# Context attention: values of two chunks per turn, shift in f16, split of the keys on GpSimd, later copy of the sums

### Which function is being tuned?

```python
def _L0_xattn_ref(q, k, v, W_q, W_k, W_v, W_o, b_o):   # q: x (32, 56, 128); k = v: ctx (32, 1500, 128)
    qh = jnp.einsum('bsd,hdk->bhsk', q, W_q)
    kh = jnp.einsum('bsd,hdk->bhsk', k, W_k)
    vh = jnp.einsum('bsd,hdk->bhsk', v, W_v)
    scores = jnp.einsum('bhqk,bhsk->bhqs', qh, kh) * inv_sqrt_dk
    attn = jax.nn.softmax(scores, axis=-1)
    ctx = jnp.einsum('bhqs,bhsk->bhqk', attn, vh)
    ctx = ctx.transpose(0, 2, 1, 3).reshape(b, s, h * d_k)
    return ctx @ W_o.T + b_o
```

### Which lines change?

The weighted values are issued after every odd chunk, for the two chunks that lie two and three back; the last two chunks of a sequence are thus issued in the next step, after its chunk 1. Softmax weights get four buffers instead of three. VectorE copies the finished sums out of PSUM not at the step's start but ahead of its sixth reduction. The row maxima are written in f16 and turned against an f16 identity, so that the shift's products are f16. ScalarE copies each third of the keys to SBUF in f32; GpSimd makes both f16 parts from that copy in two operations, where ScalarE made the high part and VectorE the low one straight from PSUM.

```diff
+    P_SLOTS = 4
+    TAIL = 2
...
+        keys_f32 = sb("c0_keys_f32", [128, SK])
+        one = sb("c0_one", [128, 1])
...
-        P = sb("c0_P", [CHUNK, 3, GROUPS, GC])
+        P = sb("c0_P", [CHUNK, P_SLOTS, GROUPS, GC])
...
-        top = sb("c0_top", [PT, 8])
+        top = sb("c0_top", [PT, 8], F16)
+        ident_f16 = sb("c0_ident_f16", [128, 128], F16)
...
-                    units.wait_read(sp, s, i, ("K", 2))
+                    sp.wait_ge(k_split, units.count("K", 2, s, i))
...
             fills = (*((Kst[v][96:97, :, :], 1.0) for v in range(SLOTS)), (V3[:, :, :, :, 24:R], 0.0),
-                     (V1[:, :, :, :, 8:R], 0.0), (V3[:, :, :, :, 24:25], 1.0), (V1[:, :, :, :, 24:25], 1.0))
+                     (one[:], 1.0), (V1[:, :, :, :, 8:R], 0.0), (V3[:, :, :, :, 24:25], 1.0), (V1[:, :, :, :, 24:25], 1.0))
             for n, (where, value) in enumerate(fills):
                 wait_pos(pool, filled, n)
                 nc.gpsimd.memset(where, value).then_inc(filled, 1)
+
+            def step(s, u, i):
+                h = u % 2
+                if isinstance(s, int) and s == -3:
+                    pool.wait_ge(filled, FILLS)
+                if not units.has("K", s):
+                    return
+                for k in range(3):
+                    part = slice(THIRD * k, THIRD * (k + 1))
+                    units.wait_read(pool, s, i, ("K", k))
+                    if k == 0 and has(s, -1, B):
+                        wait_stacked(pool, s, h, 1)
+                    nc.gpsimd.tensor_tensor(k_hi[:, 1 - h, part], keys_f32[:, part],
+                                            one[:].to_broadcast([128, THIRD]), ALU.mult).then_inc(k_hi_made, 1)
+                    pool.wait_ge(k_hi_made, units.count("K", k, s, i))
+                    nc.gpsimd.tensor_tensor(k_lo[:, 1 - h, part], keys_f32[:, part], k_hi[:, 1 - h, part],
+                                            ALU.subtract).then_inc(k_split, 1)
+
+            in_steps(pool, *steps, step)
...
                     mm = nc.tensor.matmul(ring[units.bank(h, unit)][96:128, PT * t:PT * (t + 1)],
                                           top[:, 4 * k + t:4 * k + t + 1].to_broadcast([PT, 32]),
-                                          core.ident[0:PT, 0:PT], start=True, stop=True)
+                                          ident_f16[0:PT, 0:PT], start=True, stop=True)
...
                 for c in range(CHUNKS):
                     if has(s, 0, B):
                         scores(s, u, i, c)
-                        if c > 0:
-                            weighted_values(s, u, i, c - 1)
                     for kind, k in Units.CHUNK_UNITS[u % 2][c]:
                         if units.has(kind, s):
                             make[kind](s, u, i, k)
-                if has(s, 0, B):
-                    weighted_values(s, u, i, CHUNKS - 1)
+                    if c % TAIL == TAIL - 1:
+                        for back in range(TAIL, 0, -1):
+                            at = c + 1 - TAIL - back
+                            if at >= 0 and has(s, 0, B):
+                                weighted_values(s, u, i, at)
+                            if at < 0 and has(s, 1, B + 1):
+                                weighted_values(s - 1, (u - 1) % SLOTS, i, at + CHUNKS)
...
-                if has(s, 1, B + 1):
-
+
+                def move_sums():
                     dve.wait_ge(av_done, CHUNKS * s)
                     if h == 1:
                         wait_pos(dve, heads_made, i)
                     nc.vector.tensor_copy(sums[:, :, 1 - h, :], psO[:, :, 0:S]).then_inc(o_moved, 1)
+
                 for c in range(CHUNKS):
+                    if c == 2 * TAIL - 1 and isinstance(s, int) and s >= B - 2:
+                        move_sums()
                     for kind, k in Units.CHUNK_UNITS[h][c]:
                         if not units.has(kind, s):
                             continue
+                        if (kind, k) == ("max", 2 * TAIL + 1) and has(s, 1, B - 2):
+                            move_sums()
                         unit = (kind, k)
                         bank = ring[units.bank(h, unit)]
-                        if kind == "K":
-                            dve.wait_ge(k_hi_made, units.count("K", k, s, i))
-                            at = slice(THIRD * k, THIRD * (k + 1))
-                            nc.vector.tensor_tensor(k_lo[:, 1 - h, at], bank[:, 0:THIRD], k_hi[:, 1 - h, at],
-                                                    ALU.subtract).then_inc(read["K"], 1)
-                        elif kind == "max":
+                        if kind == "max":
...
+            nc.scalar.copy(ident_f16[:], core.ident[:]).then_inc(ident_made, 1)
...
             def move_keys(s, u, i, k):
                 h, unit = u % 2, ("K", k)
                 units.wait_ready(act, s, i, unit)
-                if k == 0 and has(s, -1, B):
-                    wait_stacked(act, s, h, 1)
-                nc.scalar.copy(k_hi[:, 1 - h, THIRD * k:THIRD * (k + 1)],
-                               ring[units.bank(h, unit)][:, 0:THIRD]).then_inc(k_hi_made, 1)
+                if has(s, -2, B):
+                    act.wait_ge(k_split, units.count("K", k, s - 1, i))
+                nc.scalar.copy(keys_f32[:, THIRD * k:THIRD * (k + 1)],
+                               ring[units.bank(h, unit)][:, 0:THIRD]).then_inc(read["K"], 1)
...
-                        wait_pos(act, av_done, n - 2)
-                        nc.scalar.activation(P[:, c % 3, :, :].rearrange("p (a g) n -> p a (g n)", a=2),
+                        wait_pos(act, av_done, n - P_SLOTS + 1)
+                        nc.scalar.activation(P[:, c % P_SLOTS, :, :].rearrange("p (a g) n -> p a (g n)", a=2),
                                              psE[0:CHUNK, c % 2, :, 0:2 * GC], ACT.Exp,
                                              scale=HEAD_SCALE).then_inc(p_ready, 1)
```

More of the change, by code:

```diff
@@ L616, in context_attention @@
         rden_made = sem("c0_rden_made")
-        k_hi_made, top_made = sem("c0_k_hi_made"), sem("c0_top_made")
+        k_hi_made, k_split, top_made, ident_made = (sem(f"c0_{n}") for n in (
+            "k_hi_made", "k_split", "top_made", "ident_made"))
         e_ready, p_ready, av_done, o_moved, heads_made = (sem(f"c0_{n}") for n in (
@@ L624, in context_attention @@
         STACK_DMAS = 6 * GROUPS
-        FILLS = SLOTS + 4
+        FILLS = SLOTS + 5
         steps = (-3, B + 1, 4, B - 4, 4)
@@ L719, in shift @@
                     pe.wait_ge(top_made, s + 2)
+                    if isinstance(s, int) and s == -1:
+                        pe.wait_ge(ident_made, 1)
                 units.wait_free(pe, s, h, i, unit)
@@ L762, in weighted_values @@
                 for g in range(GROUPS):
-                    nc.tensor.matmul(psO[R * g:R * g + R, 0:3, 0:S], V3[:, h, c, g, :], P[:, c % 3, g, 0:3 * S],
+                    nc.tensor.matmul(psO[R * g:R * g + R, 0:3, 0:S], V3[:, h, c, g, :], P[:, c % P_SLOTS, g, 0:3 * S],
                                      start=(c == 0), stop=(c == CHUNKS - 1), skip_group_check=True)
                 for g in range(GROUPS):
-                    mm = nc.tensor.matmul(psO[R * g:R * g + R, 3, 0:S], V1[:, h, c, g, :], P[:, c % 3, g, 3 * S:4 * S],
+                    mm = nc.tensor.matmul(psO[R * g:R * g + R, 3, 0:S], V1[:, h, c, g, :],
+                                          P[:, c % P_SLOTS, g, 3 * S:4 * S],
                                           start=False, stop=(c == CHUNKS - 1), skip_group_check=True)
```

### What does the profiler show before the change?

How to read it: one execution, slowest core, us unless ns; L and a number is a source line. 1 busy time by engine, 2 the same in 40 slices (tenths; PEclk the granted TensorE clock), 3 DMA queues, 4 the chain that set the end, 5 groups by cost and what they waited for, 6 DMA issues and landing times. The chain is left out here.

```text
span 1949.4 us, 42821 instructions
## 1 busy us (share of the span) xinstructions
PE 1683.7 (86%) x15946; PEld 1193.7 (61%) x15946; DVE 1056.2 (54%) x2322; ACT 865.1 (44%) x1408; POOL 173.4 (9%) x123
## 2 busy tenths in 40 slices
PE   6994899989999999999997799799677765778997
PEld 2661477767767676767775577466444443547886
DVE  3554777767777676767773566555322221353223
ACT  1443366656656565656665422333232222363431
POOL 4524000000000000000000200243000000020000
PEclk9995899999999999999998799899788777869999
DMA  3002233333223332323310100000455556120000
GB/s 90 1 0 94 67 86 82 84 88 84 72 69 84 87 86 62 83 78 87 86 27 2 65 1 0 6 1 0 130 182 179 189 161 168 57 108 1 1 0 20
DMA packets 64102, 135.00 MB, mean 69 GB/s; under 512 B 28929, under 2 KB 38321, under 8 KB 63057
## 3 DMA queue, kind: packets, MB, share of 16 engines
q1 hardware_dynamic: 63952, 132.80, 23.7%
HBM read 89.45 MB, written 0.92 MB: 46 GB/s over the span
## 5 line engine op out<-in xcount | busy, mean ns | idle before, releaser
L825 DVE TENSOR_REDUCE c_thirds<-c_ring 112x1 f32<-112x500 f32 x768 | 492.6, 669 | 139.8 <-PE c_ring L712 139.1
L905 ACT ACTIVATE c_P<-c_psE 125x896 f32<-125x896 f32 x384 | 351.8, 917 | 167.2 <-PE c_psE L751 163.9
L712 PE MATMUL c_ring<-c_Kst,c_Qst 96*112 96x500 f16 x768 | 287.3, 409 | 16.2 <-DMA c_Qst<-c_q_hi 8.4
L751 PE MATMUL c_psE<-c_Qst,c_Kst 97*125 97x224 f16 x1536 | 215.5, 263 | 20.2 <-issue 20.2
L751 PEld LDWEIGHTS c_psE<-c_Qst,c_Kst 97*125 97x125 f16 x1536 | 177.4, 138 | 85.5 <-issue 49.1
L763 PE MATMUL c_psO<-c_P,c_V 125*32 125x168 f32 x3072 | 190.1, 319 | 2.4 <-ACT c_P L905 2.2
L1291 PE MATMUL c_psS<-c_ctxT,c_qk_pair 128*64 128x500 f32 x192 | 91.3, 893 | 99.2 <-DMA c_ctxT<-in_ctxT 98.9
L712 PEld LDWEIGHTS c_ring<-c_Kst,c_Qst 96*112 96x112 f16 x768 | 91.5, 131 | 101.1 <-issue 31.5
L1291 PEld LDWEIGHTS c_psS<-c_ctxT,c_qk_pair 128*64 128x64 f32 x192 | 27.1, 206 | 152.7 <-issue 133.6
L1554 ACT ACTIVATE m_hidden<-m_psH,m_b 128x448 f32<-128x448 f32 x128 | 74.9, 633 | 102.0 <-PE m_psH L1484 101.9
L1352 DVE COPY_PREDICATED c_P<-c_mask,c_masked 128x1500 f32<-128x1500 uint8 x16 | 30.0, 1872 | 163.9 <-issue 130.4
(11 more groups left out here) (269 smaller groups left out, 2522.6 us busy)
## 6 DMA issues: line engine op xcount, KB each, us to landing
c_ctxT<-in_ctxT SPq DMA_DIRECT2D x64, 750.0 KB, 7.1
c_Kst<-c_k_hi SPq DMA_DIRECT2D x256, 93.8 KB, 2.2
c_rows<-in_ctx SPq DMA_DIRECT2D x32, 750.0 KB
c_Kst<-c_k_lo SPq DMA_DIRECT2D x128, 93.8 KB, 2.2
c_Qst<-c_q_hi SPq DMA_DIRECT2D x256, 14.0 KB, 1.8
c_mask<-in_mask SPq DMA_DIRECT2D x32, 82.0 KB
c_Qst<-c_q_lo SPq DMA_DIRECT2D x128, 14.0 KB, 1.8
m_w_in<-in_m_w_in SPq DMA_DIRECT2D x2, 1024.0 KB
```

The source lines that it names most:

```text
L712: nc.tensor.matmul(ring[units.bank(h, unit)][0:PT, 0:THIRD], Qst[v][0:96, g, 2 * half:2 * half + 2, :], Kst[v][0:96, g, THIRD * third:THIR ...
L751: mm = nc.tensor.matmul(psE[0:CHUNK, c % 2, g // 2, (g % 2) * GC:(g % 2 + 1) * GC], Kst[u][:, g, CHUNK * c:CHUNK * (c + 1)], Qst[u][:, g, ...
L825: nc.vector.tensor_reduce(thirds[:, k // 3, k % 3:k % 3 + 1], bank[0:PT, 0:THIRD], AX.X, ALU.max).then_inc(read["max"], 1)
L905: nc.scalar.activation(P[:, c % 3, :, :].rearrange("p (a g) n -> p a (g n)", a=2), psE[0:CHUNK, c % 2, :, 0:2 * GC], ACT.Exp, scale=HEAD_S ...
```

### How fast was the old version?

| | |
|---|---|
| runs | 1920.29, 1926.02 and 1948.08 us, median 1926.02 |
| profiled execution | span 1949.4 us; no time of its own is given beside it |
| busy in the span | TensorE 1683.7 us (86%), VectorE 1056.2, ScalarE 865.1, GpSimd 173.4 |
| mean granted TensorE clock | 0.913 |
| a step with denominators, 601.25 to 627.65 us | 26.40 us: TensorE 26.40, VectorE 21.35, ScalarE 16.14, GpSimd 0; clock 1.00 |
| first and last maxima (line 712) | 181.8 and 1018.7 us |
| shift (line 722), in 32 steps | 512 passes, 54.5 us busy |
| largest wait of TensorE from 150 to 1200 us | scores of line 751, "issue": 20.2 us in 5 times |
| VectorE, reduction of a product (line 825) | 768 times, 492.6 us busy |
| VectorE, low part of the keys (line 819) | 96 times, 65.1 us busy |
| GpSimd, one 128 x 512 operation of another stage, f16 from f32 (line 1010) | 1154 ns |

### Did it help?

Run time went up by 0.83%.

The changed kernel takes 1948.13 us in the median of 19 runs (1939.21 to 1956.32); the kernel before takes 1933.17 us in 19 runs (1920.29 to 1964.75). The ratio is 1.0083 with a 95% interval of 1.0054 to 1.0112: slower by about 16 us, within 2%. The forecast was 1877 us, 1848 to 1912.

The account below looks back on a forecast made before the run. The prediction took TensorE to bound the context attention: 30 steps times (2.1 us saved less 0.4 of new waits) made 51 us, less 3 us for the start, so 48 us faster, at 1877 us, range 1848 to 1912.

Parts of the forecast that it names:

- TensorE bounds, so what counts is what leaves its queue: Context attention: TensorE is busy for all of a 26.40 us step, VectorE for 21.35, so only work taken off TensorE counts.
- a step 1.7 us shorter: Steady step of the context attention: 2.1 us saved on TensorE less 0.4 of new waits, over 30 steps.
- the pairs: Values issued for two chunks together: halves twelve visits to the 32-row layout, saving about 1.0 to 1.2 us a step.
- 1.0 for the shift: Shift in f16: eight passes at about 0.45 us plus 0.2 entry and exit replace 1.63 us, saving about 1.0 a step.
- I had allowed 0.4 for such waits: Denser TensorE work meets VectorE's reductions in the steps: 0.4 us a step of new waits for banks.
- the 48 that I forecast: Whole gain forecast: 51 us from 30 steps, less 3 us.
- GpSimd's split costs about 6 us at the start, hidden in the loop: Keys' split on GpSimd: 6.8 us a step, hidden in the loop; about 6 us lost at the start, 3 given back.
- VectorE does not bound, so its relief is worth nothing: Moving the keys' split takes 2 us a step from VectorE and frees a bank earlier, but VectorE does not bound.
- GpSimd beside VectorE lengthens the reductions: Strongest way to no gain: reductions a third longer, 5 us a step; VectorE bounds in the bursts, time near 1915 us.

### Why was the prediction wrong?

**The main cause.** The change took some 60 us from TensorE's own work in 31 steps and got none of it, because it turned a small slack in the transfer queue (2.4 us in the step read, some 1.5 in a usual one) into a chain that set most steps, and it delayed the start by 20 us. SyncE issued the load of the context behind the twelve transfers that stack the keys, and these now waited for GpSimd's split of the keys. With the context load moved ahead of its step's stacking the changed kernel fell from 1948.13 to 1902.3 us; with the first keys' split also ahead of GpSimd's long fills it fell to 1884.07 us, against 1927.29 for the kernel before on the same chip (ratio 0.9752). The same early load in the kernel before changed nothing (ratio 0.9992).

**"TensorE bounds, so what counts is what leaves its queue": this is the step that failed.** I forecast a step 1.7 us shorter; it went from 26.26 to 26.44 us. The claim was true of the kernel before, with TensorE busy for all of a 26.40 us step, but I did not ask what came next. The chain from one step's keys to the next step's was there: keys 9.2 us to the start of the last third, 1.0 for that, split, twelve transfers, the load's 4.5 us; in the step read its last link was ready 2.4 us early. GpSimd lengthened it by 1.6 us (last third of the keys done to the first stacking transfer: 605.60 to 606.96 us before, 627.18 to 630.14 after), and the step that I wanted, some 24.6 us, was shorter than the chain, 26.1 us in the step read after the change. TensorE waited for the load in 20 of the steps, 29.8 us in all, against 1.3 us before. Nothing of the queue was in my sum, neither its order nor its 0.63 us for each transfer.

**The gains on TensorE were right.** I forecast 1.0 to 1.2 us a step for the pairs and 1.0 for the shift, 2.1 together in the sum, which is 65 us in 31 steps. With the chain removed TensorE's busy time over 31 steps was 728.32 us against 788.14, 59.8 us less, at the same mean clock of 0.98; about 1.5 us of it are values of three chunks that only moved past the end of the last step. The step fell by only 1.15 us, to 25.11, as 0.67 us a step (20.9 us in 29 waits) went into a new wait: the third product after the shift's first half needs that half's bank, and with the shorter shift it comes before ScalarE has copied the bank out. In the step read ScalarE is in an exponential from 622.75 to 623.67 us and copies only then. I had allowed 0.4 for such waits, and looked for them at VectorE. With both orders put right the stage ended at 1025.79 us instead of 1063.45: 37.7 us of the 48 that I forecast.

The Trainium skill, "TensorEngine Tiling (Array Packing)", section "Key Properties", says that changing the tiling mode drains TensorE. The trace fits it with a cost of 0.10 us each way: 0.48 us from scores to values and 0.38 to full-width maxima, 0.22 us from values to a full-width product and 0.12 to the shift, which fills 32 columns too.

**"GpSimd's split costs about 6 us at the start, hidden in the loop": wrong on both.** The start cost 20.5 us (first maxima at 202.4 instead of 181.9). I measured from the end of the fills to the maxima of before, as if those had waited for the fills; but the stacking of the keys had begun at 165.05 us, beside the fills, and now began at 185.57, behind fills and split. The transfers from there to the first maxima took 16.8 us in both kernels, so everything moved by the same 20.5 us. In the loop the split's engine time was hidden, as forecast (1.02 and 1.13 us an operation), but its latency lay in the chain: alone in the kernel before, the split lengthened a step from 26.26 to 27.26 us and the kernel by 49 us.

**"VectorE does not bound, so its relief is worth nothing": incomplete.** With the split put back on ScalarE and VectorE and the rest of the change kept, the ratio to the kernel before was 1.0066 and a step took 26.54 us: TensorE waited 56 us in 31 steps for banks that VectorE had not read. With the early load as well a step took 26.50 us, against 25.11 with the early load and the split on GpSimd. Without that split the pairs, the f16 shift and the later copy together gain nothing here; which of them the waits eat up was not tried.

**"GpSimd beside VectorE lengthens the reductions", the way I named to no gain, did not happen:** 671 ns with the split alone put into the kernel before, and in the changed kernel, against 669. The Trainium skill, "GPSIMD Engine Reference", section "Specifications", gives contention with VectorE instructions that have two SBUF inputs or run in a 2-port mode; these reductions read PSUM, and the trace agrees. That kernel lost its 49 us elsewhere: 20 at the start, the rest in waits for the load and in a lower clock (0.96 instead of 0.98 over its steps).

### What carries over to other kernels?

When one engine is full, follow every loop that crosses steps (product, copy, transfer, load, next product) with the durations of the trace and note how early its last link lands: as long as that loop stays as it is, its slack, and not the removed work, bounds what shortening the full engine can bring. Read the slack over many steps, since one step can be a lucky one. On a queue that issues in order, put a transfer that waits for nothing ahead of one that waits for a chain. Before moving a small operation to an idle engine, look at what stands ahead of it in that engine's program at the start, and at what its longer latency feeds.

### What did the runs show that was not expected?

- A short wait can be followed by a lower clock, but not each time. In the kernel before with the split alone, TensorE was busy at a clock of 1.00, waited 1.41 us for the context until 630.36 us, and the granted clock was 0.60 from 630 to 634 us (0.50, the lower level of 1.2 GHz, from 631 on); two products of the keys took 1.59 us instead of 1.00. In the changed kernel a wait of 2.39 us was followed by a clock of 1.00, the upper level of 2.4 GHz (617.4 to 621 us). What made the difference was not tried.
- Removing the waits for the load in the changed kernel gave back 26.8 us of idle time and 14.2 us of busy time of TensorE in 31 steps, the latter at a mean clock of 0.98 instead of 0.97.
- Taking 0.5 us of values out from between two chunks exposed a bank's whole release time, 0.57 us on ScalarE and 0.68 on VectorE, when the split was back on these engines. In the profile before, the same two operations showed as no more than a few us of waits.
